# Issuing a routed pair's result transfer from ScalarE's queue in place of SyncE's, in a fused attention and mixture-of-experts kernel

## What was changed

The store of a pair's result leaves SyncE's list, where it stood two slots behind the copy, and enters ScalarE's list one slot behind the copy. Its wait for the copy, its bytes and the semaphore that it raises stay as they are.

```diff
             act[y + 1].append(("y_out", g, n))
-            sp[y + 3].append(("store_y", g, n))
+            act[y + 2].append(("store_y", g, n))
...
-                    elif what == "store_y":
-                        b, n = a
-                        i = routed_nth(b, n)
-                        at = (n - NPS[b]) * 2 * P
-                        on.wait_ge(f["y_out"], i + 1)
-                        sp.dma_start(outs[b % 2][at:at + 2 * P, :].rearrange("(v p) d -> p v d", p=P), ys[i % 3][:])\
-                          .then_inc(y_stored[i % 3], 16)
...
                         act.mul(ys[i % 3][:].rearrange("p v d -> p (v d)"), bank("y", *a)[:], 1.0 / WSC)\
                            .then_inc(f["y_out"], 1)
+                    elif what == "store_y":
+                        b, n = a
+                        i = routed_nth(b, n)
+                        at = (n - NPS[b]) * 2 * P
+                        on.wait_ge(f["y_out"], i + 1)
+                        act.dma_start(outs[b % 2][at:at + 2 * P, :].rearrange("(v p) d -> p v d", p=P), ys[i % 3][:])\
+                           .then_inc(y_stored[i % 3], 16)
```

## The program it belongs to

```python
qkv = x @ in_proj_w.T + in_proj_b
scores = einsum('bhqd,bhkd->bhqk', q * scale, k) + mask
out = (softmax(scores) @ v) @ out_proj_w.T + out_proj_b
x = layernorm(x + out)

tidx, tw = route(x, router_weight, e_bias)      # 4 of 16 experts per token
g = einsum('th,eih->tei', x, gate_w)
u = einsum('th,eih->tei', x, up_w)
yo = einsum('tei,ehi->teh', silu(g) * u, down_w)
combine = zeros((T, E)).at[arange(T)[:, None], tidx].add(tw)
routed = einsum('te,teh->th', combine, yo)
shared = silu(x @ sh_gate_w.T) * (x @ sh_up_w.T) @ sh_down_w.T
x = layernorm(x + routed + shared)
```

## Baseline

| what | value |
|---|---|
| time, median of 3 runs | 1177.56 us (1174.54 to 1182.04) |
| time of the profiled execution | 1175.34 us |
| its span in the trace | 1173.6 us |
| mean granted TensorE clock | 0.947 of full speed |
| TensorE busy | 1021.6 us, 87% |
| VectorE busy | 827.6 us, 71% |
| ScalarE busy | 621.6 us, 53% |
| GpSimd busy | 462.8 us, 39% |
| chain of waits, shares of the span | PE 54%, DVE 21%, issue 9%, POOL 5%, ACT 5%, unknown queue 3%, DMA 2%, SPq 1% |

### Its profile

How to read it: one execution, slowest core, us unless ns; L and a number is a source line. 1 busy time by engine, 2 the same in 40 slices (tenths; PEclk the granted TensorE clock), 3 DMA queues, 4 the chain that set the end, 5 groups by cost and what they waited for, 6 DMA issues and landing times.

```text
span 1173.6 us, 24711 instructions
## 1 busy us (share of the span) xinstructions
PE 1021.6 (87%) x8538; PEld 581.8 (50%) x8538; DVE 827.6 (71%) x1828; ACT 621.6 (53%) x1416; POOL 462.8 (39%) x676
## 2 busy tenths in 40 slices
PE   8999999889787999988979888979897964997995
PEld 4554444345332556554634355645534443775653
DVE  8688898777885677688647787787464573444675
ACT  4337788575454666654544566644454642443432
POOL 8751222333065223212627472204626735035361
PEclk9999999999898999999989999998989876998998
DMA  5762465434032445432717455422617544688561
GB/s 190 240 222 84 158 214 187 147 101 104 8 112 79 100 93 129 109 73 69 167 63 159 117 134 129 122 55 85 177 64 166 136 113 135 137 169 194 171 175 48
DMA packets 216678, 150.73 MB, mean 128 GB/s; under 512 B 134624, under 2 KB 192736, under 8 KB 216560
## 3 DMA queue, kind: packets, MB, share of 16 engines
q1 hardware_dynamic: 204176, 116.63, 38.8%
q0 software_dynamic: 10752, 29.37, 7.9%
q10 hardware_dynamic: 1632, 3.15, 0.8%
HBM read 52.46 MB, written 70.29 MB: 105 GB/s over the span
## 4 chain that ended last, share of the span: by engine, by line
PE 54%; DVE 21%; issue 9%; POOL 5%; ACT 5%; another core or an unknown queue 3%; DMA 2%; SPq 1%; DVEq 0%; POOLq 0%; ACTq 0%
PE bank L844 14%; PE bank L662 10%; PE bank L632 9%; PE bank L645 8%; DVE a_mx L1404 7%; PE bank L857 4%; DVE e_R L1713 2%; PE bank L635 2%; ACT a_PT L1261 2%; POOL rows L1192 1%; PE bank L694 1%; PE bank L869 1%; PE bank L748 1%; DVE e_ga L1637 1%
## 5 line engine op out<-in xcount | busy, mean ns | idle before, releaser
L1404 DVE TENSOR_REDUCE a_mx<-bank 128x1 f32<-128x512 f32 (+3 forms) x720 | 421.6, 619 | 181.0 <-PE bank L635 82.7
L1261 ACT ACTIVATE a_PT<-bank 128x512 f32<-128x512 f32 (+4 forms) x832 | 373.7, 497 | 186.3 <-PE bank L645 168.7
L645 PE MATMUL bank<-a_QS,a_KS 113*128 113x512 f16 (+4 forms) x832 | 274.2, 337 | 20.8 <-DVE a_mx L1404 18.5
L632 PE MATMUL bank<-a_KS,a_QS 112*128 112x512 f16 (+4 forms) x832 | 263.2, 336 | 26.7 <-ACT a_PT L1261 14.9
L1147 POOL TENSOR_SCALAR_AFFINE_SELECT a_PT<-a_PT 128x256 f32<-128x256 f32 (+1 forms) x288 | 111.2, 393 | 358.9 <-ACT a_PT L1261 358.1
L662 PE MATMUL bank<-a_PT,a_VG 128*17 128x512 f32 (+4 forms) x1664 | 187.7, 521 | 3.6 <-POOL a_PT L1147 2.9
L1200 POOL DMA_INDIRECT a_pool<-outs,e_slot x112 | 112.2, 1002 | 115.5 <-DMA outs<-e_ys 51.2
L1192 POOL DMA_INDIRECT rows<-e_XR,e_slot x112 | 111.7, 997 | 109.7 <-DVEq L1556 81.5
L632 PEld LDWEIGHTS bank<-a_KS,a_QS 112*128 112x128 f16 x832 | 80.2, 99 | 135.1 <-ACT a_PT L1261 62.9
L1350 ACT ACTIVATE e_tq<-bank 128x256 f32<-128x256 f32 x116 | 44.7, 385 | 188.0 <-PE bank L844 134.1
L645 PEld LDWEIGHTS bank<-a_QS,a_KS 113*128 113x128 f16 x832 | 81.3, 99 | 98.1 <-DVE a_mx L1404 39.1
(11 more groups left out here) (184 smaller groups left out, 1369.8 us busy)
## 6 DMA issues: line engine op xcount, KB each, us to landing
outs<-e_ys SPq DMA_DIRECT2D x88, 256.0 KB
rows<-a_pool SPq DMA_DIRECT2D x48, 256.0 KB, 3.6
q_dram<-p_qk SPq DMA_DIRECT2D x16, 256.0 KB, 2.8
k_dram<-p_qk SPq DMA_DIRECT2D x16, 256.0 KB, 3.9
v_dram<-p_vs SPq DMA_DIRECT2D x8, 512.0 KB, 7.0
a_QS<-q_dram SPq DMA_DIRECT2D x64, 64.0 KB
a_KS<-k_dram SPq DMA_DIRECT2D x64, 64.0 KB
a_VG<-v_dram SPq DMA_DIRECT2D x16, 256.0 KB
```

The lines of the kernel that those rows point to most:

```text
L632: mm = pe.matmul(ps[:, at:at + hi - lo], QS[p][0:MR, t // NT, h, t % NT * P:t % NT * P + P], KS[p][0:MR, piece, h % 2, 0:hi - lo], start=T ...
L645: pe.matmul(ps[:, 0:(qc + 1) * CH - q0], KS[p][0:MR + 1, kt // NT, h % 2, kt % NT * P:kt % NT * P + P], QS[p][0:MR + 1, qc, h, q0 - qc * C ...
L1261: act.activation(PT[(G + i) % 2][:, h, 0:w], bank("ST", G, i, h)[:, 0:w], ACT.Exp)\
L1404: dve.tensor_reduce(mx[:, piece, t // NT, heads[0]:heads[0] + n, t % NT], bank("S", G, u)[:, 0:n * w].rearrange("p (h k) -> p h k", h=n), ...
```

## Forecast, written ahead of the run

From about 401 to 1115 us TensorE was taken to set the pace, 87% busy against ScalarE's 53%. Terms 4 - 3 - 4.5 = -3.5 us took 1177.6 us to about 1174 us, range 1160 to 1190 us.

## On the chip

The edit hardly moved the run time (+0.33%).

The kernel after took 1179.04 us (median of 42 executions, 1172.8 to 1189.5) against 1176.05 us for the kernel before (42 executions, 1167.7 to 1183.3). The ratio is 1.0033, 95% interval [1.0017, 1.0049]: slower by 0.33%, 3.9 us, a small loss that is clear of the measurement. Single executions of either kernel spread by some 4 us, so no pair of executions alone shows the loss; what follows rests on ratios over many executions and on nine traces read at the same place.

A forecast was written before the change was run, and what follows sets the result against it.

The forecast's parts named there:

- The failed step: SyncE's ordered queue and near the end: removing store waits gives back 3 us for routed-row loads and 4.5 us of 4.7 us.
- The cost on ScalarE: 88 added issues give ScalarE 33 to 37 us of work, mostly in slack; 2 to 5 us exposed, taken as 4 us.
- the 3 us for earlier loads of routed rows: SyncE's queue: transposing loads no longer stand behind stores waiting for ScalarE's copy (169.8 us); mostly made ahead, so only 3 us.
- The 4.5 us near the end: Near the end, a copy needing its buffer waits 2.59 us on a store, 2.09 us on an unknown queue; 4.5 us returned.
- The way to the slower side: ScalarE issues wait for their copies, 0.8 us for each of 88, half exposed: about 1205 us; slower by over 1%: 0.25.

## Looking back

### Why the prediction was wrong

The forecast was 1174 us, slightly faster; measured was 0.33% slower, about 3.9 us.

**The cause of the measured loss** is the place of a single transfer. In the kernel before, the last of the 88 result stores went out ahead of three loads from `c_dram` (weights of the dense stage) in SyncE's ordered list. On ScalarE's queue it no longer holds them back: they are issued with it or before it, its first packet starts 2.37 us after its issue in place of 0.87 us, the last sequence's gathers, which wait for it, start 1.1 us later behind it, and from the store's issue to the end the kernel takes 61.2 us in place of 58.2 us. With only that one store moved to ScalarE the time was 1.0030 times that of the kernel before (95% interval 1.0012 to 1.0048); with the 87 others moved and that one left, 0.9996 (0.9973 to 1.002). That the place of this store makes the loss is shown by these two runs. That the loads ahead of it are what delays it is read from the traces, and how 1.1 us at the first gather become 3 us at the end is open.

**The failed step** is the one that removed waits: a store issued straight behind its copy was to give back 4.5 us of the 4.7 us of waiting near the end, and freeing SyncE's ordered list 3 us more. It saw that list only as something that delays. The list also gave an order: it kept the loads behind the store. The sum had no term for that order, and it alone makes a loss of 0.30%, about the whole of the 0.33%. I asked what frees the store, and not what the store's leaving sets free. The rows for it lay in the trace of before: the last store at 1115.40 us and three loads from 1115.81 us on, right behind it.

**The cost on ScalarE**, put at 4 us for 33 to 37 us of issues, and **the 3 us for earlier loads of routed rows** can't be told apart by the runs. With 87 of 88 stores moved, which has nearly all of both in it and of the 4.5 us as well, the ratio was 0.9996 (0.9973 to 1.002): the sum of the three lies between a gain of 3.2 us and a loss of 2.4 us, so that even the forecast gain of 3.5 us is just outside. The issue's length was right (0.366 us at the median). Between exponentials an issue runs beside the one under way; in the tail a copy and its issue take 1.1 us of ScalarE in turn. With the wait for the copy alone put on ScalarE the ratio was 0.9998 (0.9973 to 1.0023). Loads left up to 18 us earlier; with SyncE made to wait as before, so that they left at their old times, the ratio was 1.0051 (1.0032 to 1.007) against 1.0033 (1.0017 to 1.0049) with the loads early, so a gain of some 2 us from them is neither shown nor ruled out.

**The 4.5 us near the end** did not come either. The store on which the chain stood for 2.59 us before went out at 1094.99 us, right behind its copy, which ended at 1094.97 us: SyncE hadn't held it at all, the wait was the transfer's own time, and there was nothing to give back. The 2.09 us behind it are put down to a releaser that the profile doesn't name, and no run shows what it was. After, the chain stood on the store ahead of it, for 4.88 us; the loads from `c_dram` that used to be issued from 1095.4 us on had left from 1090.9 us on. Five copies in a row started at 1093.1 to 1099.8 us before and at 1093.1 to 1099.9 us after.

**The way to the slower side** that was named, 0.8 us for an issue and half of it exposed, 1205 us, was not what happened: the longest issue on ScalarE took 0.436 us. The sign came from elsewhere. The total missed by only 5 us; that is luck, since the three terms nearly cancelled in the sum and the loss came from a term that it didn't have.

### What to carry to other kernels

A transfer that moves to another engine's queue changes two lists: look at what it waited for in the old one, and also at what stood behind it there and will now be issued with it or ahead of it. For every transfer that something waits for at the end of a stage, list the issues within a few microseconds behind it in the old list. A loss of a few tenths of a per cent that seems to be spread over many small costs can sit in one instance: measure the interval from that instance to the end in every trace, then move that instance alone, and all but that instance.

### What the runs showed of the hardware that was not expected

**A store waits for load packets of another queue.** With three loads of 256 KB issued on SyncE's queue from 0.57 us before the store to 0.45 us behind it, the store on ScalarE's queue had its first packet 2.37 us after its issue, when 232 packets of the loads had started; then both ran together. The Trainium skill, page "DMA: Bandwidth & Descriptors", section "Queues, rings and completion order", has each DMA engine take turns between queues with work; the second part agrees with that, while the late first packet suggests that the store was not yet among the work for 1.5 us more than before. What held it there isn't shown. With only this store moved, and loads issued 1.77 and 0.66 us before it and 0.61 us behind it, its first packet came after 1.47 us.

**TensorE's results often come late in a long row of indirect transfers.** I took the exponentials that ScalarE had stood idle for, more than 0.15 us, and measured from the end of the awaited product in the profile (a modelled end) to the exponential's start, sorted by how many indirect transfers GpSimd had issued in the 8 us before:

```
kernel                    none: count, mean   4: mean   5: mean   6 or more: count, mean, longest
before                    132, 0.04 us        0.34 us   1.42 us   6, 1.50 us, 5.2 us
after                     129, 0.04 us        0.54 us   1.16 us   7, 3.61 us, 8.6 us
only last on ScalarE      131, 0.04 us        0.55 us   1.35 us   5, 5.58 us, 9.3 us
all but last on ScalarE   129, 0.04 us        0.40 us   1.19 us   7, 2.53 us, 6.9 us
```

With no indirect transfer about, the wait ends 0.04 us after the product. With six or more it ends 1.5 to 5.6 us later on the mean, though not each time (the median is 0.8 us in the kernel before), and for the longest the profile names an unknown releaser. The lateness isn't all idle time, as ScalarE did other work in between: it stood idle 0.5 to 0.9 us before each of the six in the kernel before, and 0.2 to 2.1 us before the seven in the kernel after. These delays are in the kernel before too. They are a relation seen in every trace, on few cases, and not a cause that was tested.
